# A two-layer graph network kernel: two further strided copies of each gather table, nine gathered tiles a row for ten

### What does this kernel compute?

```python
def _gin_conv(x, src, dst, n, W1, b1, gamma, beta, W2, b2):
    agg = jax.ops.segment_sum(x[src], dst, num_segments=n)
    h = x + agg
    h = jax.nn.relu(_batchnorm(h @ W1 + b1, gamma, beta))
    return jax.nn.relu(h @ W2 + b2)
...
h = _batchnorm(h, g0, b0)
h = _gin_conv(h, src, dst, n, W1a, b1a, g1, bt1, W1b, b1b)
h = jax.nn.relu(h)
h = _gin_conv(h, src, dst, n, W2a, b2a, g2, bt2, W2b, b2b)
return x + jax.nn.relu(h)
```

### What was edited?

Each table gets two further copies, one in which places four apart follow each other and one for five, in place of the one for three. `PITCH` goes from 99 to 100, so that 4 and 5 divide it. Edges at distance 0, 1, 2, 3, 4, 5, 8 and 10 can now share an index (before 0, 1, 2, 3, 6). A row of edges is nine tiles with [4, 4, 3, 2, 2, 2, 1, 1, 1] table rows, 20 in all, and 18 products. The lists are worked out accordingly, and `place` builds 18 one-hot matrices for 17.

```diff
-PITCH = NB + 1
+PITCH = NB + 2
-STRIDE = 3
-TABLE = 2 * NPOS + 8
+STRIDES = (4, 5)
+TABLE = (1 + len(STRIDES)) * NPOS + 8
...
-ROWS_OF = [2, 2, 3, 3, 3, 1, 1, 1, 1, 1]
+ROWS_OF = [4, 4, 3, 2, 2, 2, 1, 1, 1]
-PAIRED = {0: (0, 1), 2: (1, 2), 3: (1, 2), 1: (1,), 4: (2,)}
+PAIRED = {0: (2, 3), 1: (2, 3), 2: (1, 2), 4: (0, 1), 5: (0, 1), 3: (1,)}
-FIRST_AT = 7
-UNITS = FIRST_AT + T
+FIRST_AT = {0: 11, 1: 12, 2: 13, 3: 14, 6: 15, 7: 16, 8: 17}
+UNITS = 18
...
         def strided_places(table, b0, b1):
-            second = table[NPOS:2 * NPOS, :].rearrange("(r p j) f -> r p j f", r=STRIDE, j=STRIDED)
-            for r in range(STRIDE):
-                first = b0 + (r - b0) % STRIDE
-                n = len(range(first, b1, STRIDE))
-                if n:
-                    yield second[r, :, first // STRIDE:first // STRIDE + n, :], block_rows(first, b1, STRIDE)
+            for i, stride in enumerate(STRIDES):
+                copy = table[(i + 1) * NPOS:(i + 2) * NPOS, :].rearrange("(r p j) f -> r p j f", r=stride, j=PITCH // stride)
+                for r in range(stride):
+                    first = b0 + (r - b0) % stride
+                    n = len(range(first, b1, stride))
+                    if n:
+                        yield copy[r, :, first // stride:first // stride + n, :], block_rows(first, b1, stride)
...
-            step(dve.tensor_scalar(a, keys, float(STRIDE), None, ALU.is_le))
-            after()
-            step(dve.scalar_tensor_tensor(b, keys, float(2 * STRIDE), a, ALU.is_equal, ALU.max))
-            after()
-            step(dve.tensor_tensor_scan(second, b, b, 0.0, ALU.is_gt, ALU.mult))
-            step(dve.tensor_scalar(a, keys, float(STRIDE), 2.0 * STRIDE - 1, ALU.is_ge, ALU.mult))
-            step(dve.tensor_scalar(temps[3], keys, float(2 * STRIDE), 2.0 * STRIDE - 2, ALU.is_ge, ALU.mult))
-            after()
-            step(dve.tensor_tensor(a, a, temps[3], ALU.add))
-            after()
-            step(dve.scalar_tensor_tensor(b, keys, 2.0, a, ALU.mult, ALU.subtract))
-            after()
+            step(dve.tensor_scalar(a, keys, 5.0, None, ALU.is_le))
+            step(dve.scalar_tensor_tensor(temps[3], keys, 4.0, keys, ALU.is_ge, ALU.mult))
+            after()
+            step(dve.scalar_tensor_tensor(b, keys, 8.0, a, ALU.is_equal, ALU.max))
+            after()
+            step(dve.scalar_tensor_tensor(a, keys, 10.0, b, ALU.is_equal, ALU.max))
+            after()
+            step(dve.tensor_tensor_scan(second, a, a, 0.0, ALU.is_gt, ALU.mult))
+            step(dve.scalar_tensor_tensor(b, keys, 8.0, temps[3], ALU.is_ge, ALU.add))
+            after()
+            step(dve.scalar_tensor_tensor(a, keys, 10.0, b, ALU.is_ge, ALU.add))
+            after()
+            step(dve.scalar_tensor_tensor(b, keys, 3.0, a, ALU.mult, ALU.subtract))
+            after()
+            step(dve.tensor_tensor(b, b, temps[3], ALU.subtract))
+            after()
...
+            step(dve.tensor_scalar(second, second, -0.5, 2 * DROPPED, ALU.add, ALU.mult))
...
-            step(dve.scalar_tensor_tensor(keys, second, DROPPED, keys, ALU.mult, ALU.max))
+            step(dve.tensor_tensor(keys, second, keys, ALU.max))
...
-                dve.tensor_tensor(hot[:, 0:6 * P].rearrange("p (j f) -> p j f", f=2 * P),
-                                  codes[:, 0:3].unsqueeze(2).to_broadcast([P, 3, 2 * P]),
-                                  lane_ps[:, 0:2 * P].unsqueeze(1).to_broadcast([P, 3, 2 * P]),
+                lanes = lane_all[:, g * T:(g + 1) * T]
+                dve.tensor_tensor(hot[:, 0:10 * P].rearrange("p (j f) -> p j f", f=2 * P),
+                                  codes[:, 0:5].unsqueeze(2).to_broadcast([P, 5, 2 * P]),
+                                  lane_ps[:, 0:2 * P].unsqueeze(1).to_broadcast([P, 5, 2 * P]),
                                   ALU.is_equal).then_inc(hot_begun, 1)
...
```

More of the change, by code:

```diff
@@ L977, in _ @@
-            after()
-            step(dve.scalar_tensor_tensor(row_of_slot, row_of_slot, float(P * STRIDED), thirds, ALU.mult, ALU.add))
-            after()
-            step(dve.tensor_tensor(row_of_slot, row_of_slot, place_of_slot, ALU.subtract))
-            after()
-            step(dve.scalar_tensor_tensor(row_of_slot, row_of_slot, float(NPOS), strided, ALU.add, ALU.mult))
+            for n, (slot, bound) in enumerate(SLOT_OVER):
+                step(dve.tensor_scalar(slot_checks[:, n:n + 1], keys[:, slot:slot + 1], bound, None, ALU.is_le))
@@ new lines, in _ @@
+            for n, (slot, bound) in enumerate(SLOT_UNDER):
+                n += len(SLOT_OVER)
+                step(dve.tensor_scalar(slot_checks[:, n:n + 1], keys[:, slot:slot + 1], bound, None, ALU.is_ge))
+            step(dve.tensor_scalar(slot_checks[:, 7:8], keys[:, T * P:T * P + 1], DROPPED, None, ALU.is_lt))
+            slots, coded = slice(0, T * P), slice(0, LAST_PAIRED * P)
+            place_ints, lane_ints, class_ints = third_ints[:, slots], other_ints[:, slots], temp_ints[3][:, coded]
@@ new lines, in _ @@
+            after()
+            single = other[:, SORT // 2:SORT // 2 + LAST_PAIRED * P]
+            step(dve.tensor_scalar(single, class_ints, float(SINGLE), 8.0, ALU.is_equal, ALU.mult))
+            step(dve.tensor_scalar(fifths, fifths, -WHOLE, None, ALU.add))
+            fourth_row = temps[0][:, coded]
+            step(dve.scalar_tensor_tensor(fourth_row, rest_ints, float(NPOS // 4), quarter_ints, ALU.mult, ALU.add))
+            after()
+            step(dve.tensor_tensor(apart, apart, single, ALU.add))
@@ new lines, in _ @@
+            step(dve.scalar_tensor_tensor(fifth_row, fifth_row, float(NPOS // 5), fifths, ALU.mult, ALU.add))
+            after()
+            step(dve.tensor_scalar(single, copy_of, PAIR + 1.0, None, ALU.is_equal))
+            step(dve.tensor_scalar(apart, copy_of, PAIR + 2.0, None, ALU.is_equal))
+            step(dve.tensor_tensor(fifth_row, fifth_row, place_ints[:, coded], ALU.subtract))
+            after()
+            step(dve.scalar_tensor_tensor(fourth_row, fourth_row, float(NPOS + UP - UP // 4), single, ALU.add, ALU.mult))
@@ L990, in _ @@
+            after()
+            dve.sem_inc(words_ready, 1)
             dve.wait_ge(setup_products, 2)
```

126 lines of the change are left out of this document (70 added, 56 removed).

### Where does the old version spend its time?

The page is one execution under the profiler, slowest core; times in us unless marked ns, Lnnn a source line. Parts: engine busy times, 40 slices in busy tenths (PEclk is TensorE's granted clock), DMA queues, the critical chain, the costliest instruction groups (busy, mean ns, idle before and its releaser), DMA issues. The chain is left out here.

```text
span 3505.7 us, 31402 instructions
## 1 busy us (share of the span) xinstructions
PE 2532.9 (72%) x11141; PEld 1862.7 (53%) x11141; DVE 1727.6 (49%) x3666; ACT 315.8 (9%) x718; POOL 2120.5 (60%) x2243
## 2 busy tenths in 40 slices
PE   0000048888888888888888877787878778787778
PEld 0000037666666666666666655565556556555556
DVE  7999984344434344433445633333333334333347
ACT  5100040000000000000002820000000000000017
POOL 2000036777777777777773177777777777777740
PEclk9555579999999999999999999999999999999999
DMA  9500025666666666666664866666666666666658
GB/s 289 196 0 0 0 86 165 192 192 192 192 192 193 192 192 192 192 192 192 192 193 150 285 192 192 192 192 192 192 192 192 192 192 192 192 192 193 192 163 258
DMA packets 215869, 628.36 MB, mean 179 GB/s; under 512 B 40560, under 2 KB 105212, under 8 KB 215706
## 3 DMA queue, kind: packets, MB, share of 16 engines
q0 software_dynamic: 142080, 532.09, 51.3%
q1 hardware_dynamic: 73626, 94.16, 8.2%
HBM read 560.57 MB, written 65.53 MB: 179 GB/s over the span
## 5 line engine op out<-in xcount | busy, mean ns | idle before, releaser
L506 POOL DMA_INDIRECT rows<-node_rows,src_all x2220 | 2099.4, 946 | 1228.2 <-DVE code_all L1001 423.0
L577 PE MATMUL agg_ps<-rows,work 128*128 128x257 f32 (+1 forms) x7548 | 1951.4, 401 | 457.1 <-DMA rows<-node_rows,src_all 449.2
L577 PEld LDWEIGHTS agg_ps<-rows,work 128*128 128x128 f32 x7548 | 1361.8, 193 | 1001.0 <-DMA rows<-node_rows,src_all 774.2
L1089 DVE SCALAR_TENSOR_TENSOR acc<-agg_ps,in_first,acc 128x257 f32 (+1 forms) x222 | 107.6, 485 | 1671.0 <-PE agg_ps L577 1671.0
L1065 DVE TENSOR_TENSOR work<-lane_all,lane_ps 128x1152 f32<-128x1152 f32 x222 | 298.8, 1346 | 0.0
L532 PE MATMUL lane_ps<-checks,ones 128*128 128x12 f32 x2 | 0.6, 378 | 361.5 <-DVE checks L984 361.5
L726 ACT ACTIVATE bn_root<-bn_var 128x2 f32<-128x2 f32 x3 | 0.6, 203 | 2732.1 <-DVE bn_var L1031 2732.1
L602 PE MATMUL mm_ps<-sum_major,w_a 128*128 128x128 f32 x1568 | 239.1, 287 | 0.3 <-DVE sum_major L1100 0.2
L602 PEld LDWEIGHTS mm_ps<-sum_major,w_a 128*128 128x128 f32 x1568 | 218.9, 196 | 23.9 <-issue 0.7
L1057 DVE TENSOR_TENSOR work<-code_all,lane_ps 128x768 f32<-128x768 f32 x222 | 209.5, 944 | 2.2 <-issue 2.2
L689 PE MATMUL mm_ps<-w_b,work 128*128 128x256 f32 x784 | 178.9, 390 | 23.3 <-ACT work L762 15.2
(11 more groups left out here) (180 smaller groups left out, 960.9 us busy)
## 6 DMA issues: line engine op xcount, KB each, us to landing
rows<-node_rows,src_all POOLq DMA_INDIRECT x2220, 3.5
node_rows<-acc SPq DMA_DIRECT2D x27, 910.0 KB
node_rows<-acc SPq DMA_DIRECT2D x55, 260.0 KB
acc<-in_x SPq DMA_DIRECT2D x13, 896.0 KB, 11.0
rows<-in_x SPq DMA_DIRECT2D x13, 896.0 KB, 7.1
out<-acc SPq DMA_DIRECT2D x13, 896.0 KB
node_rows<-acc SPq DMA_DIRECT2D x28, 390.0 KB
node_rows<-acc SPq DMA_DIRECT2D x13, 130.0 KB
```

What stands on the lines that cost most here:

```text
L506: pool.indirect_dma_start(tile_rows(k, 0, ROWS_OF[t] * DP), None, tables[layer][:, :], bass.IndirectOffsetOnAxis(src_all[:, g * T + t:g * ...
L577: mm = pe.matmul(agg_ps[g % 2][:, 0:width], hot[:, unit * P:(unit + 1) * P], tile_rows(k, row, width), start=(t == 0 and n == 0), stop=(t ...
L1089: dve.scalar_tensor_tensor(to, agg_ps[g % 2][:, 0:width], lanes[:, g:g + 1], to, ALU.mult, ALU.add).then_inc(sums_added, 1)
```

### What were the times without the change?

| | us |
|---|---|
| median of 3 runs | 3507.71 (3506.19 to 3509.21) |
| the profiled execution | 3507.55 |
| its span | 3505.7 |
| first gather of the first walk | 482.28 |
| last L506 of the first walk, first L506 of the second | 1884.45, 1999.34 |
| last L506 of the second walk | 3385.91 |
| busy: PE, POOL, DVE, ACT | 2532.9, 2120.5, 1727.6, 315.8 |

### What did the forecast say?

Walks bound by the number of gathers, setup by DVE, the stretch between by the dense stage: 3507.55 + 12.7 - 138.8 + 12 + 1.5 + 23 - 138.8 + 0 = 3279.2, some 3280 us; range 3262 to 3320.

### Did it help?

The edit saved 6.0% of the run time.

| | us |
|---|---|
| median now | 3296.35 (4 runs, 3294.64 to 3299.62) |
| median before, on the same chip | 3507.14 (4 runs) |
| ratio | 0.9397 (95% interval 0.9385 to 0.9409) |
| the profiled execution now, its span | 3299.62, 3297.8 |

The account below looks back on a forecast made before the run.

Parts of the forecast that it names:

- Gathers removed: Both walks: nine gathers a row of edges for ten, at 1.25 us each, 138.8 us less in each walk.
- All three conditions: Walks: a four-row tile costs POOL no more, transfers fit at 237 GB/s, PE's row fits, 10.59 us against 11.25.
- Rivals 2 and 3: Walks: transfers become the bound, some 3850 us, chance 0.03; or four-row tiles cost POOL 0.95 us more, 3700 us, 0.03.
- rival 1: First walk: PE becomes the bound; at 11.6 us a row it costs 39 us, 3318 us; chance 0.10.
- The shorter ring: First walk's start: POOL waits for ring places at tiles 16, 25 and 33, +12 us (ends +5 and +25).
- The setup: Ahead of the first gather: longer vector instructions on DVE for the lists, +12.7 us (11 to 15).
- The stores between the walks: Second table's stores, before the second walk: three copies at 372 GB/s, +23 us (ends +18 and +35).
- The signs given for this part: Between the walks: stores at 370 GB/s and 136 to 140 us from last gather to first, for 114.9.
- Ahead of the first store: Start of the dense stage between the walks: PE also has the last row's inserted blocks to do, +1.5 us.
- the tail: Last dense stage, behind the last gather: its work is the same, +0 us.

Follow-up runs that it names:

- the second profile: The changed kernel itself, unaltered, measured and profiled once more on the same chip: 3295.85 us, ratio 0.9386.

### Why was the prediction right, and where it was short?

**Gathers removed: right.** 138.8 us was the forecast for each walk. The second, which has nothing else in it, lost 138.5. All three conditions held: the record of a gather stayed at 0.946 us with four table rows in a tile, the transfers ran at 237 GB/s where the run with 27 table rows shows room to 320, and PE's row took 10.58 us against 10.59. Rivals 2 and 3 are excluded by the run with 27 rows, rival 1 by PE's 95% and by the run with 21 products, which shows its signature.

**The shorter ring: right.** The replay put the waits at tiles 16, 25 and 33 with 2.6, 15.6 and 8.5 us; the trace has 2.7, 15.5 and 10.2 beyond the usual 0.30. Against the waits of before this is +13 for +12 (28.4 for 15.5). The ring of 40 moved them by 3.8 us for 3.7, so the mechanism, places still held by tiles that PE has not done, is shown and not only read.

**The setup: right, and blind to a larger thing.** +12.7 for +12.7, from the price of a vector instruction by its columns. But the same setup held 11.5 us that no step looked at, since the edit didn't touch them: POOL's first wait for `in_src`, 37 us long, with a DMA share of 0.13 in it. The prediction read the windows of the setup only where the tables are stored.

**The stores between the walks: the mechanism right, the size short.** This is the term that was mis-sized: +23 predicted, +35.5 measured (+33.6 in the second profile), just above its upper end (+35). The step was "what they can shows in the setup, where they ran unpaced: 372 GB/s", taken as 39.1 MB / 372 = 105.2 us and 0.8 behind it. With the 1.8 us added for the short rows and the ten DMAs the stretch was to be 107.8 us; it was 120.3. In its place the windows give: 39.1 MB at the 349 GB/s of the middle are 112.1 us, 6.9 more. The 14 us at the beginning moved 332 GB/s, 0.7 us short of that pace. The 34 at the end moved 280, and their 9.5 MB would have been 27.3 us, so 6.7 were lost there, some 5 of them in the last six, while one DMA engine finished alone. The sum is 119.5 of the 120.3 measured.

So the step had two things wrong. The rate was taken from ten microseconds of a mix with half its bytes in pieces of 1040 B, and it is now two thirds; that the pieces move the rate is shown by 414 against 357, that they are all of the step from 372 to 349 is not, as this window alone varies from 344 to 366 with three copies. And the end of a full queue was priced at 0.8 us. The last issue is now 7.0 us ahead of the gather (1919.39 to 1926.35), where it was 2.5 (1996.85 to 1999.34). The small pieces of the last chunk are not the cause of that, for the kernel that stores it in one piece ends the same way; why one engine is behind is open. The signs given for this part, stores at 370 GB/s and 136 to 140 us between the walks, both failed: 349, and 154.3 us (151.3 in the second profile). Both ends of the range were in hand and the nearer one was taken, though the text names the reason for the farther ("if the short rows cost more").

On the 358 GB/s between HBM and SBUF of the Trainium skill, page "DMA: Bandwidth & Descriptors", section "Where 436 GB/s comes from", set aside in the prediction for the 372 of the trace: it would have given an estimate of 109.3 us, nearer to the 120.3 than mine. That is no confirmation, for the rate here was 344 to 357 in the profiles of kernels with these copies and 414 in long pieces, 16% above the rule. By these runs it is the form of the pieces that moves the rate, and no single figure serves.

**Ahead of the first store: +4.0 for +1.5.** This profile has a granted clock of 0.67 in the stretch behind the last gather, and the products of the last blocks at the lower of the two levels (1.2 for 2.4 GHz). PE's timeline there, and the window:

```profile
1782.85 0.77 PE L611 MATMUL mm_ps<-sum_major,w_a 128*128 128x128 f32 x4 [0.21 <-DVE sum_major L1139]
1783.55 0.79 PE L615 MATMUL mm_ps<-degree_row,shift_row 1*128 1x128 f32 x2
1784.27 1.22 PE L611 MATMUL mm_ps<-sum_major,w_a 128*128 128x128 f32 x4
...
1775.00:1800.00 25.00, 16.14 (x64) 11.81 (x64) 8.72 (x37) 3.60 (x10) 0.00 (x0) 0.67 0.01 3
```

PE had just been idle for 1.08 us ahead of the last transposes. In six other profiles of kernels with this end the same two passes still take 0.48 us there, and the first store comes 31.0 to 33.4 us behind the last gather; the same kernel has 0.80 for 0.67 in this window in its second profile, and 32.9 us. So the change itself is worth some +1 to +3 of the +4.0, and the rest is this execution. Likewise the tail, +3.5 here, is 119.3 to 123.3 us over the kernels with the same last stage.

**The sum.** +0 (setup), +1.6 (first walk), +14.9 (between), +0.3 (second walk), +3.5 (tail) are the 20 us by which the profiled execution is above 3279. In the second profile they are +0.2, +1.1, +11.9, +0.3 and +2.2, together 16. The median is 17 above; the stores are 12.5 of the 20 and 10.6 of the 16. Every term that missed missed upward, so nothing cancelled, and the time stayed in its range because the range had 40 us of room above 3280.

### What carries over to other kernels?

When an engine is bound by the number of its instructions, cost an edit that makes fewer and larger ones by that number, but then look at what the larger ones have to be prepared from: here 35 of the 278 us of gathers saved went to one copy more of a table, in a stretch where the copies could not hide, and 13 each to the setup and the ring. Take a transfer's rate from a row with the same mix of piece lengths, and if there is none, lean to the far end. And look for windows with a DMA share that is a small fraction of one while something waits: a transfer that sits on two engines shows as 0.13, and one row more or less in it was worth 12 us here.

### What did the runs show of the hardware that I had not expected?

- A load of 46 rows ran on 2 of 16 DMA engines (share 0.13, 44 GB/s), with 45 rows and 1 row apart the share stayed full until they had landed (1.07, 232 GB/s, with other loads among them). It was worth 12 us of 3296.
- Stores from SBUF to DRAM at a full share: 414 GB/s in pieces of 7280 B, 340 to 357 with two thirds of the bytes in pieces of 1040 B, whether in three, seven or ten DMAs a chunk; 372 in one window with half of the bytes in them. A full share, 1.01 to 1.09, says nothing of the rate.
- At the end of the stores of three copies one DMA engine finished 2 to 5 us behind the other fifteen (share 0.06 to 0.07, some 20 GB/s), also with the last chunk in one piece. With two copies in the kernel before the share was 1.02 up to the end. The cause is open.
- A gather of 128 indices took POOL 0.946 us and 0.30 to the next, with 1 to 4 table rows of 1040 B an index, at up to 320 GB/s.
- With a ring of 40 places for 38 a gather's record is 2 ns longer, 2.6 us in the second walk. The cause is open.
